# A state-space block with a ternary feed-forward of four layers on eight cores: the 4096-wide layers of tiles 2 and 3 by seven products two levels deep

## The diff under test

In tiles 2 and 3 each of the seven block products of a 4096-wide layer (a phase f, 4 steps of it) is itself made of seven products of quarter blocks (`INNER`), with matmuls of 128 x 256: 56 steps a tile, 28 a layer, each of seven products of 16 matmuls. The partial results of the outer level are kept as fp32 sums in SBUF. A phase without an output (kinds I, A, B) only fills or adds to these sums, and in kinds A and B VectorE adds each bank straight into them; phases with an output (X, O) combine them, on VectorE, ScalarE and GpSimd. The outer weight sums S1 to S4 are made in tile 1 and stored in DRAM (`keep_sum`); the inner ones are made for each step, one on GpSimd (`usum1`), three on VectorE (`usum`). Weights come in four loads of 512 KB a step. Most of the scan of these tiles moves into the gated layer, and two blocks are stored and loaded again in the second layer (`spill`, `fill`).

```diff
+PHASES = (("M1", "A11", "B11", "I"), ("M2", "A12", "B21", "O"), ("M6", "S2", "T2", "A"), ("M5", "S1", "T1", "B"),
+          ("M7", "S3", "T3", "X"), ("M4", "A22", "T4", "O"), ("M3", "S4", "B22", "O"))
+INNER = (("a11", "b11", 0), ("s1", "t1", 1), ("s3", "t3", 2), ("s2", "t2", 3), ("a12", "b21", 0), ("a22", "t4", 1),
+         ("s4", "b22", 2))
+V_NOW = {"I": {2: ("c",), 3: ("b",), 4: ("d",)},
+         "A": {1: ("a",), 2: ("c",), 3: ("b",), 4: ("d",), 5: ("f1",), 6: ("f3",)},
...
+         "X": {2: ("c",), 3: ("b",), 4: ("d",), 6: ("o4",)},
+         "O": {1: ("a",), 2: ("c",), 3: ("b",), 4: ("d",), 5: ("f1",), 6: ("f3",)}}
+V_NEXT = {"X": {0: ("o1",), 1: ("o3",), 2: ("o2", "q3", "q2")}, "O": {0: ("f2",)}, "A": {0: ("f2",)}, "B": {0: ("f2",)}}
+A_NOW = {"I": {1: ("a",), 5: ("f1",), 6: ("f3",)}, "A": {}, "B": {},
+         "X": {1: ("a",), 5: ("f1",), 6: ("f3",)}, "O": {}}
...
+G_NOW = {"I": {}, "A": {}, "B": {}, "X": {5: ("u4", "u1"), 6: ("u3",)}, "O": {}}
+G_NEXT = {"I": {}, "A": {}, "B": {}, "X": {0: ("u2",)}, "O": {0: ("q3", "q2")}}
...
+def tasks(lay, f):
+
+    if f == 0:
+        return (("t1",), ("t2",), ("t3",), ("t4",))
+    if f == 1:
+        return (("T1a", "T1b"), ("T2a", "T2b"), ("t1", "t2", "T3a"), ("t3", "t4", "T3b"))
+    if f == 2:
+        return (("T4a",), ("T4b", "t1"), ("t2", "t3"), ("t4",))
...
@@ the second layer's normalisation and the scan, where they are put @@
+            put((t, 0, 3), "scan0", t)
+            for n in range(36):
+                put((t, 0, 4 + n // 3, n % 3), "scan", t, n)
...
+            for c in range(NB):
+                put((t, 2, max(7 * 8 + 5, 7 * 9 + 8 * c - 7)), "brx", t, c)
+                put((t, 2, 7 * 9 + 8 * c), "br0", t, c)
+                put((t, 2, 7 * 9 + 8 * c + 1), "br1", t, c)
+                put((t, 2, 7 * 9 + 8 * c + 3), "br2", t, c)
+                put((t, 2, 7 * 9 + 8 * c + 5), "br3", t, c)
...
@@ SyncE @@
+        def keep_sum(lay, m, name, k):
+            s = RINGH[(TB - 1, lay, m)][{"S3": "A21", "S4": "A12"}.get(name, name)]
+            e.wait_ge(v_s, n_s(TB - 1, lay, m, k))
+            e.dma_start(hid_s[lay][(int(name[1]) - 1) * 16 + m], ring[s][:]).then_inc(w_out[s], 16)
...
@@ TensorE @@
+        def product(t, g, pos):
+
+            lay, f, s = g // 28, g // 4 % 7, g % 4
+            w, x, i = INNER[pos]
+            if pos < 4:
+                n = 4 * g + i
...
+                    h, i0 = divmod(n - 6, 4)
+                    name = ("f1", "f3", "f2", "d")[i0]
+                    if name == "d" or kind(t, h) in "ABO":
+                        e.wait_ge(k_v, KV[(t, h, name)])
+                    else:
+                        e.wait_ge(k_a, KA[(t, h, name)])
+            elif pos == 4:
+                if kind(t, g) in "IX":
+                    e.wait_ge(k_a, KA[(t, g, "a")])
+                else:
+                    e.wait_ge(k_v, KV[(t, g, "a")])
+            elif pos == 5:
+                e.wait_ge(k_v, KV[(t, g, "c")])
+            else:
+                e.wait_ge(k_v, KV[(t, g, "b")])
...
+            out, src, rhs = kbank(t, g, i), ubuf(t, g, w), sub(t, lay, f, x)
+            for h in range(2):
+                for c in range(8):
+                    o = h * 1024 + c * 128
+                    q = e.matmul(out[:, h * 256:(h + 1) * 256], src[:, o:o + 128], rhs[:, c * 256:(c + 1) * 256],
+                                 start=(pos < 4 and h == 0 and c == 0), stop=(c == 7), skip_group_check=True)
+            q.then_inc(k_p, 1)
...
@@ VectorE @@
+        def collect(t, g, name):
...
+            if name in ("a", "c", "b", "d"):
+                i = ("a", "c", "b", "d").index(name)
+                dst = {"I": u[3], "A": u[3], "B": v[3], "X": pq(g, 4), "O": pq(g, 4)}[kd]
+                e.wait_ge(k_p, n_k(t, g, i))
...
+                e.tensor_tensor(dst, kbank(t, g, i)[:], other, op=OP.add).then_inc(k_v, 1)
+            elif name[0] == "f":
+                i, b, pos = {"f1": (0, 0, 4), "f3": (2, 1, 5), "f2": (1, 2, 6)}[name]
+                e.wait_ge(k_p, n_k(t, g, pos))
+                e.wait_ge(*made(t, g, home, i))
+                dst = {"A": u, "B": v}[kd][i] if kd in "AB" else pq(g, i + 1)
+                e.tensor_tensor(dst, kbank(t, g, b)[:], src[i], op=OP.add).then_inc(k_v, 1)
...
+        def step(t, g, pos):
...
+            for name in V_NOW[kind(t, g)].get(pos, ()):
+                collect(t, g, name)
+            if pos == 4:
+                usum(t, g, "s4")
+            if pos == 6 and g + 1 < STEPS:
+                usum(t, g + 1, "s2")
+            if pos == 0 and g:
+                usum(t, g, "s3")
+            names = tasks(lay, f)[s]
+            j = {0: 0, 3: 1, 5: 2}.get(pos)
+            if f == 6 and lay == 1:
+                if pos == 5 and names:
+                    outer(t, s - 1)
+            elif j is not None and j < len(names):
+                task(t, lay, f, names[j])
...
@@ GpSimd @@
+        def usum1(t, g):
+            for name in ("a21", "a22"):
+                u = RINGS[(t, g)][name]
+                e.wait_ge(w_in[u], LOADED[("u", t, g, name)])
+            x = ubuf(t, g, "s1")
+            e.tensor_tensor(x[:], x[:], ubuf(t, g, "a22")[:], op=OP.add).then_inc(k_s1, 1)
```

More of the change, by code:

```diff
@@ new lines, with kind, _stepcounts @@
+A_NEXT = {"I": {0: ("f2",)}, "A": {}, "B": {},
+          "X": {0: ("f2",), 4: ("e2", "e3"), 5: ("e0", "e1")}, "O": {2: ("e2", "e3"), 3: ("e0", "e1")}}
+G_NOW = {"I": {}, "A": {}, "B": {}, "X": {5: ("u4", "u1"), 6: ("u3",)}, "O": {}}
+G_NEXT = {"I": {}, "A": {}, "B": {}, "X": {0: ("u2",)}, "O": {0: ("q3", "q2")}}
+def kind(t, g):
+    return PHASES[g // 4 % 7][3]
+def _stepcounts(now, late):
+    out, n = {}, 0
+    for t in range(TB, NT):
+        for g in range(STEPS + 1):
+            for pos in range(7):
+                if g:
+                    for name in late.get(kind(t, g - 1), {}).get(pos, ()):
+                        n += 1
+                        out[(t, g - 1, name)] = n
+                if g < STEPS:
+                    for name in now[kind(t, g)].get(pos, ()):
+                        n += 1
+                        out[(t, g, name)] = n
+    return out
@@ new lines, with _taskcounts @@
+EARLY = ((11, "e1", 0, 8), (11, "e2", 0, 4), (11, "e3", 0, 4), (11, "e4", 0, 4), (14, "e2", 4, 7), (14, "e3", 4, 7),
+         (14, "e4", 4, 7), (15, "e3", 7, 8), (15, "e2", 7, 8), (15, "e4", 7, 8))
+def _taskcounts():
+    out, n = {}, 0
+    for t in range(TB, NT):
+        for _, name, lo, hi in EARLY:
+            n += 1
+            out[(t, name, lo)] = n
+        for lay in range(2):
+            for f in range(7):
+                for names in tasks(lay, f):
+                    for name in names:
+                        for part in (("T1", "T2", "T3") if name[0] == "p" else ("",)):
+                            n += 1
+                            out[(t, lay, f, name + part)] = n
+        for part in ("p3T1", "p3T2", "p3T3", "T4a", "T4b"):
+            n += 1
+            out[(t, 1, 6, part)] = n
+    return out
@@ L104, in _ring @@
     order = list(range(6))
-    first, hid, last = [], {}, []
+    first, hid, last, steps, spare = [], {}, [], {}, {}
     for t in range(NT):
@@ L108, in _ring @@
         first.append(w)
+        if t >= TB:
+            u = dict(zip(("a21", "a22", "a11", "a12", "s2", "s3"), (6, 7, *w[26:30])))
+            x, y = w[30], w[31]
+            for g in range(STEPS):
+                steps[(t, g)] = u
+                free = ((x, g - 1, 5), (y, g - 1, 6), (u["a11"], g, 0), (u["a21"], g, 1), (u["s3"], g, 2),
+                        (u["a12"], g, 4), (u["a22"], g, 5), (u["s2"], g, 6))
+                u, x, y = dict(u, a21=x, a22=y), u["a22"], u["s2"]
+                u["s2"] = steps[(t, g)]["a21"]
+            spare[t] = [e for e in free if e[0] < 6]
+            order = [e[0] for e in spare[t]]
+            last.append([order[k % 6] for k in range(n_units(t))])
+            k = n_units(t) % 6
+            order = order[k:] + order[:k]
+            continue
         cur = dict(zip(("A11", "A21", "A22", "A12", "S1", "S2"), w[26:32]))
@@ L120, in _ring @@
         order = order[k:] + order[:k]
-    return first, hid, last
-RING1, RINGH, RING3 = _ring()
+    return first, hid, last, steps, spare
+RING1, RINGH, RING3, RINGS, SPARE = _ring()
 def _loads():
@@ L281, in _build @@
[L281 to L285, removed]
+    xn = [by_tile(f"xn{f}", 4096, BF16, "h", 8192 * f, ("XN", 0)) for f in range(2)]
+    xt = {n: by_tile(f"x{n}", 2048, BF16, "i", 4096 * i, ("XT", 0)) for i, n in enumerate(("T1", "T2", "T4"))}
+    w3sb = by_tile("w3sb", DM, F32, "f", 12288, ("SA", 1))
@@ L286, in _build @@
+    quad = [place(f"quad{i}", 2048, F32, POOL + 8192 * i) for i in range(2)]
+    tail = {(t, i): place(f"tail{i}_{t}", 2048, BF16, slot_at(SLOTS[t]["SA" if i == 6 else "SB"]) + 12288)
+            for t in range(TB, NT) for i in (6, 7)}
     S3AT = {"A11": ("h", 8192), "A12": ("h", 12288), "A21": ("i", 8192), "A22": ("i", 12288),
```

(91 more changed lines are left out.)

485 lines of the change are left out of this document (444 added, 41 removed), and 1 row of the table V_NOW.

## The computation

```python
def reference(x, A, B, C, D, gamma, beta, w1, s1, w2, s2, h1, sh1, h2, sh2, w3, s3):
    xn = layernorm(x)                                    # x: [16, 2048, 1024]
    xB = einsum('bsd,nd->bsn', xn, B)
    state_t = tanh(state @ A.T + xB_t)                   # scan over s, 128 states
    out = einsum('bsn,dn->bsd', states, C) + D * xn
    attn = layernorm(out + xn) * gamma + beta
    h = silu(xn @ w1.T * s1) * (xn @ w2.T * s2)          # 1024 -> 4096
    h = gelu(h @ h1.T * sh1)                             # 4096 -> 4096
    h = gelu(h @ h2.T * sh2)                             # 4096 -> 4096
    ffn = h @ w3.T * s3                                  # 4096 -> 1024
    return x + attn + ffn
```

## Baseline

| | |
|---|---|
| median of four executions | 5083.08 us |
| lowest and highest | 4638.71 and 5160.05 us |
| the profiled execution, its own time | 4641.26 us |
| its span (slowest core, core 4) | 4639.4 us |
| spans of the eight cores | 4605.6 to 4639.4 us |
| granted TensorE clock, mean of each core | 0.981 to 0.987 |
| TensorE, VectorE, ScalarE, GpSimd busy | 95%, 46%, 26%, 12% |
| mean DMA rate of the core | 131 GB/s |

### One profiled run, no edit

The page is one execution under the profiler, slowest core; times in us unless marked ns, Lnnn a source line. Parts: engine busy times, 40 slices in busy tenths (PEclk is TensorE's granted clock), DMA queues, the critical chain, the costliest instruction groups (busy, mean ns, idle before and its releaser), DMA issues.

```text
span 4639.4 us, 59837 instructions; the slowest of 8 cores (4605.6 to 4639.4 us)
## 1 busy us (share of the span) xinstructions
PE 4390.0 (95%) x20010; PEld 2001.3 (43%) x20416; DVE 2127.8 (46%) x2809; ACT 1184.0 (26%) x1864; POOL 579.9 (12%) x635
## 2 busy tenths in 40 slices
PE   6989998899899899999899999999989999999998
PEld 3434443344444444444344444444434444444443
DVE  5742234421377332652357633454247743346343
ACT  4432211111144231111125332111113433211110
POOL 4510001210142000110014100010003400001000
PEclk9999999999999999999999999999999999999999
DMA  7667788796523542432352222243244222233215
GB/s 167 152 154 167 154 181 203 182 187 168 197 103 113 186 141 87 134 128 87 127 191 86 80 86 87 87 148 111 90 162 152 90 78 87 84 120 131 100 64 204
DMA packets 165544, 609.35 MB, mean 131 GB/s; under 512 B 18816, under 2 KB 18944, under 8 KB 164992
## 3 DMA queue, kind: packets, MB, share of 16 engines
q1 hardware_dynamic: 140688, 511.83, 32.1%
q0 software_dynamic: 24560, 93.66, 13.0%
HBM read 566.95 MB, written 140.51 MB: 152 GB/s over the span
## 4 chain that ended last, share of the span: by engine, by line
PE 85%; DMA 6%; DVE 4%; issue 3%; SPq 1%; ACT 1%; POOL 0%; DVEq 0%; POOLq 0%; ACTq 0%
PE bank L769 61%; PE bank L715 15%; PE bank L807 7%; DMA ring<-h2t 2%; DMA xin<-x 1%; DMA h2b<-ring 1%; DMA ring<-h1t 1%; DVE slot L973 1%; PE pC L651 1%; DVE part L1024 1%; SPq L579 0%; PE bank L622 0%; PE pC L632 0%; DMA ring<-w3s 0%; ACT xnb L1154 0%
## 5 line engine op out<-in xcount | busy, mean ns | idle before, releaser
L769 PE MATMUL bank<-slot,ring 128*128 128x512 bf16 x14045 | 3135.5, 381 | 56.1 <-DVE part L1046 36.6
L769 PEld LDWEIGHTS bank<-slot,ring 128*128 128x128 bf16 x14336 | 1409.9, 99 | 1726.0 <-issue 84.4
L1046 DVE TENSOR_TENSOR part<-bank,part 128x512 f32<-128x512 f32 x384 | 264.7, 689 | 982.8 <-PE bank L769 971.7
L1218 ACT ACTIVATE slot<-part,spks 128x512 bf16<-128x512 f32 x384 | 277.3, 722 | 1287.0 <-DVE part L1046 1285.6
L807 PE MATMUL bank<-ring,slot 128*128 128x512 bf16 x1814 | 423.8, 391 | 37.5 <-DMA ring<-w3s 26.7
L991 DVE TENSOR_TENSOR ring<-ring,ring 128x2048 bf16<-128x2048 bf16 x128 | 156.8, 1225 | 654.1 <-PE bank L769 173.3
L1207 ACT COPY part<-bank 128x512 f32<-128x512 f32 x384 | 224.8, 585 | 908.7 <-PE bank L769 906.8
L1024 DVE TENSOR_TENSOR part<-bank,part 128x512 f32<-128x512 f32 x384 | 260.8, 688 | 139.1 <-PE bank L715 132.4
L807 PEld LDWEIGHTS bank<-ring,slot 128*128 128x128 bf16 x1856 | 183.5, 100 | 266.5 <-issue 66.9
L1186 ACT COPY part<-bank 128x512 f32<-128x512 f32 x384 | 218.9, 585 | 221.2 <-PE bank L715 120.0
L715 PE MATMUL bank<-xT,ws 128*128 128x512 bf16 x1004 | 243.9, 383 | 26.0 <-ACT part L1186 24.9
(11 more groups left out here) (75 smaller groups left out, 2146.4 us busy)
## 6 DMA issues: line engine op xcount, KB each, us to landing
ring<-h1b SPq DMA_DIRECT2D x192, 512.0 KB, 3.4
ring<-h2b SPq DMA_DIRECT2D x192, 512.0 KB, 3.4
ring<-w12b SPq DMA_DIRECT2D x96, 512.0 KB, 4.4
ring<-w3s SPq DMA_DIRECT2D x84, 512.0 KB, 4.2
ring<-h1t POOLq DMA_DIRECT2D x64, 512.0 KB, 6.7
h1b<-ring SPq DMA_DIRECT2D x64, 512.0 KB, 4.9
ring<-h2t POOLq DMA_DIRECT2D x64, 512.0 KB, 7.9
h2b<-ring SPq DMA_DIRECT2D x64, 512.0 KB, 6.3
```

What stands on the lines that cost most here:

```text
L769: i = e.matmul(out[:], src[:, c * 128:(c + 1) * 128], chunks(rhs, c, c + 1), start=(c == 0 and pos in (0, 1, 3)), stop=(c == 15), skip_gro ...
L1046: e.tensor_tensor(p[:], ps[:], p[:], op=OP.add).then_inc(v_h, 1)
L1218: e.activation(chunks(outblock(t, 1 + lay, q), m, m + 1), src[:], AF.Gelu, scale=spk[:, mb:mb + 1]).then_inc(a_h, 1)
```

## Forecast, written ahead of the run

TensorE was taken to bound the kernel, with VectorE moved close to it; matmul savings less VectorE, wait, scan and store costs were stated as some 40 us less on 4639 us; 80 off the median of 5083 gave 5000 us, range 4570 to 5130.

## Measured

The edit cost 4.7% of the run time.

The changed kernel is slower: ratio to the kernel before 1.0469, 95% interval 1.0449 to 1.0490. In some executions of either kernel the cores of one die, or of both, show a lower granted TensorE clock and take longer; without these the changed kernel takes 4851 to 4861 us and the one before 4637 to 4639 us. The median of all seven executions is 5056.2 us, that of the ten of before 4810.0 us.

The account below looks back on a forecast made before the run.

Parts of the forecast that it names:

- TensorE without long waits before: 4096-wide layers before the change: TensorE runs without gaps, 216 ns a matmul of 512 columns, 773 us a tile.
- products of 256 columns at 108 to 112 ns a matmul: Tiles 2 and 3: 6272 matmuls of 256 columns take 677 to 702 us; the two tiles save 140 to 190 us.
- The step that VectorE does 9.7 us of work in a step of 12.1 us: New loop: VectorE needs 9.7 us in most phases, about 11 with cross terms, 13 in the second phase.
- an overfull VectorE and in-order waits: 4096-wide layers: 5 us a layer, 27 to 40 us a tile in the second; in-order waits 15 to 20 us a tile.
- the scan and the stores: Scan in the gated layer and stores of sums in tile 1: 10 to 20 us in all.
- The rival that was named: GpSimd's sums share memory ports with VectorE: part of the slower case; slower by over 2% had chance 0.33.
- the strongest way to the other side: New loop: lockstep of products and additions, and shared ports; 2 us more in each of 112 steps, about 4780 us; chance 0.33.
- the central case: Whole kernel: some 40 us less on a trace of 4639 us, 1%; within 2% had chance 0.47.
- Its other half: New loop: products and additions run in lockstep, as a bank's second product waits for the addition of its first; no separate size.

## Review

### Why the prediction was wrong

A stage is the two 4096-wide layers of one tile, 56 steps of the new loop; its times are those of tile 2 on core 4.

**Cause.** The change puts a sum on GpSimd into every step, and up to four merges (additions of fp32 partial results), beside a VectorE that was meant to be busy four fifths of the time. While a GpSimd operation reads SBUF, a VectorE operation with two SBUF inputs does not get done: of VectorE's 112 fourth weight sums 68 started within a GpSimd sum, and each of them ended 1.08 to 1.09 us after it. VectorE's 716 operations of a stage took 783 us instead of the 597 they take with GpSimd's operations cut to a few columns; the stage took 884 us instead of 745, and 797 before the change. With GpSimd's operations cut, the kernel took 4562 us, 1.6% less than before (ratio 0.9836, 95% interval 0.9794 to 0.9879); with them, 4852 us, 4.7% more.

Of these 290 us, 225 went when GpSimd's sum alone was cut (4627 us). With two fills in the sum's place, which keep GpSimd at work for 3.6 us a step but read nothing, the kernel took 4630 to 4637 us. So the reads of the sum cost some 215 to 220 us, as much as the whole loss of 214 us. The other 65 us went with the merges. Their hold shows in the trace (the weight sums with two SBUF inputs that start within a merge end 1.08 to 1.15 us after it too), but how much of the 65 us is the hold and how much a wait for the merges' results was not separated.

**What held.** TensorE without long waits before, and products of 256 columns at 108 to 112 ns a matmul: the changed kernel's 16 matmuls of one product follow each other in 1.75 us, 109 ns each (from the starts of neighbouring products), so 6272 take 686 us, inside the 677 to 702 us that were forecast. The saving of the matmuls was there, and it was not what failed.

**What failed.** The step that VectorE does 9.7 us of work in a step of 12.1 us, with sums of 1.225 us and fp32 passes of 1.28 us. Those durations came from 4096-wide layers in which GpSimd was busy 29 of 797 us, and they were carried into a loop in which it is busy 420 of 884. They did not carry: the fourth weight sum took 2.4 to 2.7 us, the two later passes of the normalisation 2.05 to 2.28, the fp32 addition in SBUF 1.66 instead of 0.71; only additions from PSUM kept their 690 ns. The forecast put 60 us a tile on an overfull VectorE and in-order waits, on top of the 24 us by which a stage of before exceeded its matmuls (797 against 773 us). Measured, the stage exceeded its 686 us of matmuls by 198 us, 174 more than before in place of 60. Of these 174, 139 went with GpSimd's operations and 35 stayed, so VectorE's own load and the waits had been put too high: that error hid a part of the other.

**The sum and the range.** By their middles the terms of the forecast add up to 28 us less (165 saved, 122 for VectorE in two tiles, 15 for the scan and the stores), not to the 40 that it states. The last term was small too: the gated layers and the 4096-wide layers of tile 1 grew by 29 us in all. The forecast was of a time that falls, from 5083 to 5000 us; it rose by 4.7%. That the median of all executions, 5056 us, lies between the stated 4570 and 5130 us is no merit of the mechanism but of a range made wide enough for the spread of before.

**The rival that was named.** That GpSimd's sums share ports with VectorE was part of the strongest way to the other side, at 2 us more a step and 4780 us. It was 2.5 us a step (139 us over 56 steps), on a trace of 4830 us; it had a chance of 0.33, and the central case left it out altogether. With its own 2 us in 112 steps on top of the forecast of 40 us less, it would have read 4823 us. Its other half, products that wait for the addition of their bank, was 23 us of TensorE's waits in the stage, against 109 us of waits for VectorE's weight sums. The trace of before had a sign of it: in the gated layer of tile 2, where GpSimd makes three of the seven weight sums, one of VectorE's weight sums of 512 columns started within a GpSimd sum and took 1378 ns, where the median is 412.

**The page on it.** The Trainium skill, SBUF — State Buffer, section "Who interferes with whom", states that "A DVE instruction with two SBUF inputs contends with a GpSimd instruction that reads SBUF", not with one that only writes it, and that a VectorE instruction with at most one SBUF input, outside its two-port modes, does not. The runs agree in all three parts: the fourth weight sum at 2.4 to 2.7 us beside GpSimd's sum, at 1.22 us beside GpSimd's fills, and additions from PSUM at 690 ns throughout. The same page, section "Summary: rules for kernel authors", has the one that issues second blocked until the first finishes. The traces agree: VectorE's sum ended 1.08 us after the GpSimd sum within which it began, near the 1.22 us it takes alone, and with GpSimd's sum in four pieces its longest was 2.2 instead of 5.0 us.

**The clock.** In the stages of the changed kernel the granted clock was 0.95, where it had been 0.99 before and 0.98 with GpSimd's operations cut. By the ratio of the clocks that is some 27 us of the 139 (3% of 884 us), an estimate; TensorE's busy time for the same matmuls was 36 us longer (737 against 701 us), and how much of that is the clock was not separated.

**What is open.** With GpSimd's operations cut, a stage still takes 59 us over the matmuls' own time. They hold 16 to 17 us of waiting for a load of C in the second layer, which now waits for two blocks to be stored first, about 22 us of TensorE's waits for VectorE and 3 to 5 us of waits for weights; the rest was not taken apart. That VectorE's own load sets its part is argued only, from a run in which 49 us more of it lengthened a stage by 51 us; no run without VectorE's differences gave a time.

### What to carry to other kernels

Before work is moved to an idle GpSimd, or VectorE is loaded beside it, sort VectorE's operations by where their inputs lie: those with two inputs in SBUF cannot run while GpSimd reads SBUF, and their durations are to be taken from a stretch of the trace in which GpSimd is busy as it will be, or priced with the wait. A sum of 4.1 us on GpSimd cost VectorE more (131 us a tile) than doing the sum itself (69 us): with the sum on VectorE the stage took 831 us in place of 884. Where GpSimd must take part, operations that only write cost little (4630 to 4637 us with two fills a step, 4627 us without the sum), and shorter operations cost less (stages of 844 and 833 us with the sum in four pieces). A place beside VectorE's additions from PSUM should cost least too; no run tried it.

### What the runs showed of the hardware

- VectorE's two-input operations in SBUF do not run beside a GpSimd operation that reads SBUF, and do run beside one that only writes: 2399 ns and 1224 ns for the same sum. GpSimd is held in turn: of its 96 fp32 merges `quad<-quad` of 512 columns, the 92 that started within such a VectorE operation took 2.11 us or more, the other four 1.27.
- A fill of bf16 by VectorE is no cheap operation: 128x4096 in 3472 ns, all 32 of them, against 2285 ns for a difference of two inputs of the same size with GpSimd's operations cut.
- A matmul of 256 columns with its own weight load of 128 columns runs at 109 ns, half of the 216 ns of one of 512 columns: the weight load, 98 ns by the trace, was still hidden.
